# A retention layer with an int8-style gate on eight cores: VectorE's slot and the x transposes in another order, unit 0's values summed by halves

**Profile.** One profiled execution on the slowest core, in us unless ns is written; L12 is line 12 of the kernel. 1 busy time (PEld: TensorE's weight loads), 2 busy tenths in 40 slices (PEclk: granted clock), 3 DMA queues, 4 the chain that ended last, 5 costly groups with the idle time before them and its releaser, 6 DMA issues.

```text
span 643.6 us, 12570 instructions; the slowest of 8 cores (637.4 to 643.6 us)
## 1 busy us (share of the span) xinstructions
PE 597.1 (93%) x3453; PEld 311.3 (48%) x3520; DVE 356.0 (55%) x773; ACT 298.4 (46%) x806; POOL 169.5 (26%) x349
## 2 busy tenths in 40 slices
PE   1878888999999999999999999989889999999997
PEld 1444444444555555555555555545444444444443
DVE  6566664655666666666666666645543434343421
ACT  2545655555666655565555566555541212121210
POOL 2233331132222222322222222322212121313133
PEclk9989999999999999999999999999989999999999
DMA  8974311153452343533443353466711323232212
GB/s 243 327 135 140 136 51 50 49 115 84 99 122 77 82 90 79 130 83 83 103 112 84 83 130 84 118 92 117 183 21 49 116 83 114 82 116 81 82 50 81
DMA packets 24433, 66.83 MB, mean 104 GB/s; under 512 B 3120, under 2 KB 3376, under 8 KB 23984
## 3 DMA queue, kind: packets, MB, share of 16 engines
q1 hardware_dynamic: 19088, 50.80, 24.8%
q0 software_dynamic: 5136, 15.21, 14.5%
q10 hardware_dynamic: 144, 0.03, 0.0%
HBM read 64.45 MB, written 8.39 MB: 113 GB/s over the span
## 4 chain that ended last, share of the span: by engine, by line
PE 79%; DMA 7%; issue 4%; DVE 4%; ACT 2%; POOL 1%; SPq 1%; POOLq 0%; DVEq 0%; ACTq 0%
PE psP L918 28%; PE psO L1088 17%; PE psP L915 14%; PE psP L1009 8%; PE psT L873 5%; DMA zt_r<-x_tm 4%; DMA sw_r<-qk_r 2%; PE psO L962 2%; PE psO L958 2%; PE psS L983 2%; PE psC L933 1%; POOL ep L389 1%; DMA wt_r<-wvg 1%; ACT xn_r L723 1%; DVE sm L548 1%
## 5 line engine op out<-in xcount | busy, mean ns | idle before, releaser
L918 PE MATMUL psP<-wt_r,xn_r 128*128 128x512 bf16 x990 | 238.0, 381 | 3.5 <-DMA wt_r<-wvg 1.5
L918 PEld LDWEIGHTS psP<-wt_r,xn_r 128*128 128x128 bf16 x1024 | 95.1, 98 | 94.9 <-issue 3.0
L915 PE MATMUL psP<-xn_r,wt_r 128*128 128x512 bf16 x496 | 122.5, 386 | 3.6 <-ACT xn_r L723 2.9
L510 DVE SCALAR_TENSOR_TENSOR zs<-psO,ep,gs 128x256 bf16<-128x256 f32 x128 | 61.9, 484 | 115.5 <-POOL ep L389 115.1
L1088 PE MATMUL psO<-xn_r,zt_r 128*128 128x512 bf16 x499 | 113.1, 380 | 0.7
L387 POOL TENSOR_TENSOR ep<-ep 128x1 f32<-128x1 f32 x128 | 24.0, 188 | 285.6 <-DVE ep L501 285.6
L756 ACT CAST vt<-psP 128x256 bf16<-128x256 f32 x128 | 47.6, 372 | 98.9 <-PE psP L918 92.9
L1088 PEld LDWEIGHTS psO<-xn_r,zt_r 128*128 128x128 bf16 x512 | 49.7, 98 | 57.9 <-issue 1.0
L389 POOL TENSOR_TENSOR ep<-ep,sm 128x1 f32<-128x1 f32 x128 | 72.3, 565 | 18.4 <-POOL ep L387 0.2
L915 PEld LDWEIGHTS psP<-xn_r,wt_r 128*128 128x128 bf16 x512 | 49.0, 99 | 55.9 <-issue 7.0
L441 POOL TENSOR_TENSOR wt_r<-sw_r,wt_r 128x512 f32<-128x512 f32 x32 | 40.4, 1264 | 126.2 <-DVE sw_r L710 126.2
(11 more groups left out here) (70 smaller groups left out, 655.0 us busy)
## 6 DMA issues: line engine op xcount, KB each, us to landing
zt_r<-x_tm SPq DMA_DIRECT2D x16, 512.0 KB, 6.7
sw_r<-qk_r SPq DMA_DIRECT2D x64, 128.0 KB, 2.6
xs<-x_tm SPq DMA_DIRECT2D x16, 512.0 KB, 3.6
wt_r<-x_tm SPq DMA_DIRECT2D x16, 512.0 KB, 3.7
out<-wt_r SPq DMA_DIRECT2D x32, 256.0 KB, 2.0
wt_r<-wvg POOLq DMA_DIRECT2D x14, 512.0 KB, 5.5
xs<-rhsT SPq DMA_DIRECT2D x8, 512.0 KB, 3.5
xn_r<-wo POOLq DMA_DIRECT2D x4, 1024.0 KB, 11.0
```

The source lines that it names most:

```text
L510: v.scalar_tensor_tensor(zs[:, 1024 * p + 256 * i:1024 * p + 256 * i + 256], ps_o[out_bank(t)][:, 0:256], fcl[:, t % 8:t % 8 + 1], gs[:, 1 ...
L915: ins = t.matmul(b[:, 0:512], wqk[h % 2][:, c, 128 * k:128 * k + 128], xnT[:, tg, c, :], start=(c == 0), stop=(c == NC - 1))
L918: ins = t.matmul(b[:, 0:512], xnT[:, tg, c, 128 * (k - 2):128 * (k - 2) + 128], wvg[h % 2][:, c, :], start=(c == 0), stop=(c == NC - 1))
```

**Old kernel.**

- median of 3 runs: 735.49 us (646.29 to 752.97)
- profiled execution: 645.31 us
- its span (slowest of 8 cores): 643.6 us (cores 637.4 to 643.6)
- TensorE busy: 597.1 us, 93%
- VectorE busy: 356.0 us, 55%
- ScalarE busy: 298.4 us, 46%
- GpSimd busy: 169.5 us, 26%
- TensorE share of the chain that ended last: 79%

**Reference program.**

```python
xn = layernorm(x)                                   # per row, 1024 wide
q, k = xn @ wq, xn @ wk * 128 ** -0.5               # 8 heads of 128
v, g = xn @ wv, xn @ wg                             # 8 heads of 256
qr, kr = rope(q), rope(k)                           # cos and sin tables
qk = (qr @ kr.T) * decay_mask                       # causal, decaying per head
qk = qk / clip(abs(qk.sum(-1)), 1.0, None)
out = qk @ v
out = out * rsqrt(mean(out * out) + 1e-5)           # per head
s = (silu(g) * out) @ wo
# the gate: rows of xn and columns of rhs rounded to 127 steps
gate = silu(int8_matmul(xn, rhs))
y = x + s * gate
```

**Change tried.** SyncE loads x tiles 4 to 7 ahead of the second megabyte of head 0's value weights. Unit 0's value fills are summed in four PSUM banks (two of them borrowed from the outputs), first over the first half of the 1024 rows of the weights, then over the second, with the transposes of x tiles 4 to 7 between them. In units 1 to 4 each x transpose comes one fill earlier. In VectorE's slot of a unit, the side work (maximum, scale, rounding) is cut in three parts and these, the two x tiles, the floors, the z tiles and the rope stand in another order. The diff, cut to its core:

```diff
+def proj_bank(u, k):
+    return k - 2 if u == 0 and k >= 2 else k % 2        # proj_banks = psP0, psP1, psO0, psO1
-    uses = [("x", i) for i in range(4)]
+    uses = [("x", i) for i in range(8)]
...
     def sync(s):
         x_loads(s, range(4))
         s.dma_start(out=wqk_f, in_=d_wqk[0]).then_inc(s_wf[0], 16)
-        for k in range(2):
-            s.dma_start(out=wvg_f[:, 2048 * k:2048 * k + 2048], in_=d_wvg[0][:, 2048 * k:2048 * k + 2048]
-                        ).then_inc(s_wf[1 + k], 16)
+        s.dma_start(out=wvg_f[:, 0:2048], in_=d_wvg[0][:, 0:2048]).then_inc(s_wf[1], 16)
+        x_loads(s, range(4, 8))
+        s.dma_start(out=wvg_f[:, 2048:4096], in_=d_wvg[0][:, 2048:4096]).then_inc(s_wf[2], 16)
         s.dma_start(out=cs[:, 0:1024], in_=d_cs[:, 0:1024]).then_inc(s_cs[0], 16)
-        x_loads(s, range(4, 8))
...
     def gpsimd(g):
                 for i in range(4, 8):
                     rstd(i)
+                g.wait_ge(s_wf[2], 16)
                 head_wqk(g, 1)
...
             if u >= 2:
                 factor(4 * u - 5)
-            if u >= 1:
-                factor(4 * u - 4)
             if u in X_N:
                 rstd(X_N[u][0])
             if u >= 1:
+                factor(4 * u - 4)
                 factor(4 * u - 3)
...
     def vector(v):          # side_first is cut into side_first (maximum), side_scale, side_second, side_third
-        rope_cos(0)
         stats(7)
         normalise(6)
         normalise(7)
+        v.wait_ge(s_wf[2], 16)
+        v.tensor_copy(wvg[0][:, 6:8, :], wvg_f[:, 3072:4096].rearrange("p (c f) -> p c f", c=2)
+                      ).then_inc(s_cD, 1)
+        rope_cos(0)
         rope_sin(0)
...
             keys(a)
             if a >= 1:
                 floor(4 * a - 1)
+            side_first(u)
+            if xn:
+                stats(xn[0])
+            if a >= 1:
                 ztile(4 * a - 1)
             mask(4 * a + 1)
-            side_first(u)
+            side_scale(u)
+            floor(4 * a)
             if u < NU:
                 rope_cos(u)
-            floor(4 * a)
-            if xn:
-                stats(xn[0])
             mask(4 * a + 2)
             ztile(4 * a)
-            floor(4 * a + 1)
             if xn:
                 normalise(xn[0])
+            floor(4 * a + 1)
+            side_second(u)
             mask(4 * a + 3)
             ztile(4 * a + 1)
-            side_second(u)
+            side_third(u)
             if len(xn) > 1:
                 stats(xn[1])
+            floor(4 * a + 2)
             if u < NU:
                 rope_sin(u)
-            floor(4 * a + 2)
             ztile(4 * a + 2)
...
     def scalar(s):
         x_tile(3)
+        half(0, 0)
+        half(0, 1)
+        x_tile(4)
+        x_tile(5)
+        x_tile(6)
         s.wait_ge(s_wf[2], 16)
-        s.copy(wvg[0][:, 4:8, :], wvg_f[:, 2048:4096].rearrange("p (c f) -> p c f", c=4)
+        s.copy(wvg[0][:, 4:6, :], wvg_f[:, 2048:3072].rearrange("p (c f) -> p c f", c=2)
                ).then_inc(s_cA, 1)
-        for u in range(NU):
+        x_tile(7)
+        for k in range(4):
+            value_gate(0, k)
+        for u in range(1, NU):      # x_tile(X_T[u][0]) now ahead of value_gate(u, 1), X_T[u][1] ahead of (u, 2)
...
     def tensor(t):
+        def first_values(k, half):
+            b = proj_banks[proj_bank(0, k)]
+            if half == 0:
+                if proj_before(0, k):
+                    t.wait_ge(s_drn, proj_before(0, k))
+                t.wait_ge(s_cD, 2)
+            else:
+                t.wait_ge(s_cA, 2)
+                t.wait_ge(s_cD, 3)
+            for c in range(4 * half, 4 * half + 4):
+                ins = t.matmul(b[:, 0:512], xnT[:, 0, c, 128 * (k - 2):128 * (k - 2) + 128],
+                               wvg[0][:, c, :], start=(c == 0), stop=(c == NC - 1))
+            if half == 1:
+                ins.then_inc(s_fill, 1)
...
-        for u in range(NU):
+        fill(0, 0)
+        fill(0, 1)
+        x_tile(4)
+        first_values(2, 0)
+        first_values(3, 0)
+        x_tile(5)
+        first_values(4, 0)
+        first_values(5, 0)
+        x_tile(6)
+        first_values(2, 1)
+        first_values(3, 1)
+        x_tile(7)
+        first_values(4, 1)
+        first_values(5, 1)
+        for u in range(1, NU):
...
             fill(u, 2)
             tile_step(a, 1)
+            if u in X_T:
+                x_tile(X_T[u][0])
             fill(u, 3)
             tile_step(a, 2)
             if u in X_T:
-                x_tile(X_T[u][0])
+                x_tile(X_T[u][1])
             fill(u, 4)
             tile_step(a, 3)
-            if u in X_T:
-                x_tile(X_T[u][1])
             if u >= 2:
                 z_unit(u - 2)
```

More of the change, by code:

```diff
@@ L93, in out_bank_used, with proj_before @@
     return max((n for n in range(t) if out_bank(n) == out_bank(t)), default=None)
-X_T = {0: (4, 5, 6, 7), 1: (8, 9), 2: (10, 11), 3: (12, 13), 4: (14, 15)}
+def proj_bank(u, k):
+    return k - 2 if u == 0 and k >= 2 else k % 2
+def proj_before(u, k):
+    last = [6 * w + j + 1 for w in range(max(u - 1, 0), u + 1) for j in range(6)
+            if (w, j) < (u, k) and proj_bank(w, j) == proj_bank(u, k)]
+    return last[-1] if last else 0
+X_T = {1: (8, 9), 2: (10, 11), 3: (12, 13), 4: (14, 15)}
 X_N = {1: (9, 10), 2: (11, 12), 3: (13, 14), 4: (15,)}
@@ L111, in transposes_in_order @@
 def transposes_in_order():
-    uses = [("x", i) for i in range(4)]
-    for u in range(NU):
-        if u >= 1:
-            uses.append(("k", u - 1))
-        uses += [("x", i) for i in X_T.get(u, ())[:2]]
+    uses = [("x", i) for i in range(8)]
+    for u in range(1, NU):
+        uses.append(("k", u - 1))
+        uses += [("x", i) for i in X_T.get(u, ())]
         if u >= 2:
             uses.append(("z", u - 2))
-        uses += [("x", i) for i in X_T.get(u, ())[2:]]
         if rhs_block(u - 1) is not None:
@@ L228, in build_nc @@
     ps_o = [nc.alloc_psum_tensor(f"psO{k}", [128, 512], F32).ap() for k in range(3)]
+    proj_banks = ps_p + ps_o[:2]
     ps_c = nc.alloc_psum_tensor("psC", [128, 512], F32).ap()
@@ L324, in sync @@
                 s.wait_ge(s_cA, 2)
-                s.wait_ge(s_cD, 2)
+                s.wait_ge(s_cD, 3)
                 x_loads(s, range(12, 14))
@@ L548, in side_first, with side_scale @@
             step(v.reduce_max(ram, side_tile(n), axis=AX.X, apply_absolute_value=True))
+        def side_scale(u):
+            n = rhs_block(u)
+            if n is None:
+                return
             v.wait_ge(s_v, nv[0])
@@ L564, in side_second, with side_third @@
             step(v.tensor_scalar(xt, xt, ric[:, n:n + 1], None, ALU.mult))
+        def side_third(u):
+            n = rhs_block(u)
+            if u == X0 + NT:
+                row_scales()
+            if n is None:
+                return
+            xt = side_tile(n)
             dst = staging_free("r", n)
@@ L691, in vector @@
                 diagonals(1)
-            if u == X0 + NT:
-                row_scales()
             if u == NU - 2:
@@ L750, in value_gate @@
             p = u % 2
-            b = ps_p[k % 2]
+            b = proj_banks[proj_bank(u, k + 2)]
             s.wait_ge(s_fill, 6 * u + 2 + k + 1)
@@ L799, in scalar @@
             half(u, 1)
-            if a >= 0:
-                state(4 * a)
-                squares(4 * a)
+            state(4 * a)
+            squares(4 * a)
             value_gate(u, 0)
[L804 to L810, removed]
+            state(4 * a + 1)
+            squares(4 * a + 1)
             if u in X_T:
                 x_tile(X_T[u][0])
[L813 to L816, removed]
+            value_gate(u, 1)
+            state(4 * a + 2)
+            squares(4 * a + 2)
             if u in X_T:
                 x_tile(X_T[u][1])
+            value_gate(u, 2)
+            state(4 * a + 3)
+            squares(4 * a + 3)
             if u >= 2:
@@ L825, in scalar @@
             value_gate(u, 3)
-            if u == 0:
-                x_tile(6)
-                x_tile(7)
             n = rhs_block(u - 1)
@@ L893, in fill @@
             h, tg = UNITS[u]
[L894 to L897, removed]
+            b = proj_banks[proj_bank(u, k)]
+            if proj_before(u, k):
+                t.wait_ge(s_drn, proj_before(u, k))
             if tg == 0 and k == 0:
@@ L904, in fill @@
             if tg == 0 and k == 2:
[L905 to L910, removed]
+                t.wait_ge(s_wvg[h % 2], 16 * ((h + 1) // 2))
+                t.wait_ge(s_wvg2[h % 2], 16 * ((h + 1) // 2))
             if h == 0 and k == 0:
@@ L986, in tile_step @@
         def tile_step(a, i):
[L988 to L992, removed]
+            outputs(a, i)
+            state(a, i)
+            if i < 3:
+                scores(a, i + 1)
         def scale_rows(g):
@@ L1020, in tensor @@
             x_tile(i)
-        for u in range(NU):
+        fill(0, 0)
[12 more added lines that the diff above has]
```

(7 more changed lines are left out.)

**Estimate beforehand.** The prediction took TensorE to bound the kernel. Its terms, 2 (start) + 5 (units 2 to 4) + 1 (first side-work units) = 8 us off the profiled 645.31 us, gave 638 us, range 630 to 646 us.

**Outcome.** Faster: a run takes 3.0% less time than it did.

The kernel after took 627.0 us (median of 4 runs, 625.91 to 653.51). Against the kernel before the ratio is 0.9696, with a 95% interval of 0.9668 to 0.9724: 3.0% faster, some 19.6 us. Disturbed executions (735.49 and 752.97 us before, 653.51 us after) are not in the ratio. The profiled execution took 626.74 us, its span is 625.0 us on the slowest core (620.7 to 625.0). The forecast was 638 us, in a range of 630 to 646 us.

A forecast was written before the change was run, and what follows sets the result against it.

The forecast's parts named there:

- VectorE's order has almost nothing to win: From 176 to 500 us TensorE is busy 315.09 of 324.00 us, leaving almost nothing for a better order of VectorE's work.
- 1 us for all of the order's effect: First side-work units, 96 to 112 us: the split VectorE slot may return 1 us of idle TensorE there or little later.
- The start, 2 us: Unit 1 starts at 37.1 us instead of 38.35, 1.3 us, plus about 0.7 us if its slow first fill half recovers.
- Units 2 to 4, 5 us: A fill between the x-tile and z transposes sharing one bank hides three waits for ScalarE's copies, 5 us.
- The rival: VectorE's new order makes TensorE wait 0.9 us longer in each of 24 units, ending about 660 us; chance slower 0.04.

**Why the prediction was wrong.**

The main cause of the 19.6 us is the new order of VectorE's work in a unit. Alone, with the start, the loads and the x transposes left as they were, it took 634.64 us against 646.96 us: 12.3 us. Two moved statements carry nearly all of that (635.71 us against 646.87 us with only these two). For each tile VectorE computes a floor, GpSimd makes the factor for the rows' norms from it (1.13 us in which VectorE stood idle), and VectorE multiplies the output by it, the z tile, which frees the output's PSUM bank. One statement puts the side work's maximum (1.21 us) into that idle time; the other puts the sine products or the gate's drain there, by doing the third tile's floor ahead of them. Loads, unit 0 by halves and the earlier x transposes, without the new order, gave 5.4 us. The two together gave about 2 us more than the sum.

**VectorE's order has almost nothing to win, since TensorE is busy 315.09 of 324.00 us in the middle: wrong, and the failing step.** The forecast had 1 us for all of the order's effect, and alone it gave 12.3 us. For the twenty units where three output banks turn the argument was right (255.1 us before and after). But the kernel was treated as one long middle. In units 5 to 8 (from the key transposes of unit 4 to those of unit 8) two output banks turn, and the time went from 57.4 to 52.3 us, 5.1 us. In the first three of these the trace before shows TensorE waiting 1.14 or 1.15 us for a z tile, 3.4 us in all; in the fourth it waits for the weights of head 2, whose load GpSimd issues behind the factor of a third tile; in the kernel after it was issued 1.0 us earlier against TensorE's work. The forecast had read the stretches from 96 to 112 us and from 176 to 500 us: the first z tile wait lies in the one, and the other two and the wait for the weights lie between them (up to 124.8, 139.1 and 150.3 us). In the unit of the row scales and at the start of the last stage, inside the second stretch, a mask and a rounded tile stood behind a z tile that waited 1.13 us for its factor; in the slowest core's trace TensorE waited 1.50 and 2.44 us for them and then ran at the lower clock. That was 1.6 and 2.7 us on the median core.

The Trainium skill (Perfetto Trace Analysis, "Optimization Strategy") says that the same gap repeated over a stretch, on the engine that should be saturated, can mean that there is too little SBUF or PSUM for the next tile. The traces agree in part: the 1.14 us gap stood only where two banks turned, but it went with these two banks kept, by VectorE's order alone.

**The start, 2 us: right in its mechanism.** The wait for the late cast of the value weights was forecast at 2 us and measured 2.30 us; unit 1 starts at 38.03 us, not at the 37.1 us forecast, 0.3 us earlier than before. Its first fill ran at the full clock, which the forecast counted by half. In all 1.4 us up to the first key transposes, 0.6 us less than said.

**Units 2 to 4, 5 us: right in its mechanism, a little small.** A fill between the transposes took away all three waits for ScalarE's copy. With the transposes moved and VectorE's old order these units won 4.1 us, since three x tiles were then not yet normalised (2.3 us of waits); with the new order they won 6.4 us.

**The rival, a z tile held behind the reduction and the later rope costing 0.9 us in each of 24 units: nowhere.** Twenty units kept their length within 0.1 us. The reduction took the place of an idle wait, and the z tile behind it starts 1.34 us after its floor, before and after.

Beyond the 8 us forecast lie then about 4 us in units 5 to 8, 1.6 us at the row scales, 2.7 us in the last stage and 1.4 us in units 2 to 4, less 0.6 us at the start. That makes 17 us of the 17.9 us by which the median core became shorter; the slowest core, which sets the time, gained 1 to 2 us more.

**What to carry to other kernels.**

Read each regime of a kernel by its own buffers: where fewer banks turned here, a chain over three engines (VectorE, GpSimd, VectorE) that cost nothing in twenty other units stopped TensorE, and a busy share over the whole middle hid it. Read what ended each gap as well: four gaps of like length in four units had two releasers, a z tile and a load of weights. Look on the helper engine for waits in the middle of its program order (here 1.13 us for a factor) and put independent work of that length into them; moving only the early link ahead (the first tile's floor) won 1.1 us while other work still stood before the last link. And look at what follows a gap: TensorE waits of 1.50 and 2.44 us were followed by matmuls at half the clock, though one of 2.30 us in the kernel after was not.

**What the runs showed of the hardware.**

Short waits can cost the clock. Before, in the 9 us around the wait of the last stage, and in the stretch from 433 to 436 us behind the waits at the row scales (length, busy us of PE, PEld, DVE, ACT, POOL, then PEclk, DMA share, GB/s):

```profile
471.00:480.00 9.00, 6.34 (x29) 2.82 (x29) 3.81 (x7) 2.81 (x4) 1.05 (x3) 0.81 0.00 0
...
433.00:436.00 3.00, 3.00 (x9) 1.11 (x10) 1.42 (x4) 0.75 (x3) 1.05 (x4) 0.58 0.88 132
```

Ahead of the second one TensorE had worked 2.58 of 4.40 us (428.6 to 433 us) and waited 1.50 us at one go; the granted clock was 0.58 on average and 0.50 from 434 to 436 us, which is the lower level, 1.2 GHz. With the third tile's floor moved, the same place has one wait of 0.33 us and a clock of 1.00. The length of a single wait does not decide it: in the start of the kernel after, TensorE waited 2.30 us, and the clock behind it was 1.00 (33.7 to 38 us). The Trainium skill (TensorE: Matmul & The Clock Gate, "What's actually happening") names these two levels, and in its section "Wait — 56ns, not 53.3ns?" gives 426.7 ns from one 512-column matmul to the next at the lower. In the kernel before, the 7 matmuls recorded of unit 1's first fill start from 38.35 to 40.91 us, 427 ns apart, at a granted clock of 0.50 (38.35 to 40.35 us), so the trace agrees.

GpSimd's tiny steps grow beside some of VectorE's instructions. After, the first step of a factor (L397, 128x1) takes 0.19 us at 111.30 us, beside the maximum, but 0.50 us at 113.76 us, beside the cosine product of two bf16 tiles, and 0.56 us beside the scaling of a float32 tile, which reads one tile only (L581):

```profile
113.53 0.68 DVE L534 TENSOR_TENSOR t<-qk_r,cs_r 128x1024 bf16<-128x1024 bf16 x1
113.76 0.50 POOL L397 TENSOR_TENSOR ep<-ep 128x1 f32<-128x1 f32 x1 [1.57 <-DVE ep L512]
...
115.75 0.74 DVE L581 TENSOR_SCALAR xs<-xs,sm 128x1024 f32<-128x1024 f32 x1
115.98 0.56 POOL L397 TENSOR_TENSOR ep<-ep 128x1 f32<-128x1 f32 x1 [1.03 <-DVE ep L512]
```

Its mean over the kernel rose from 188 to 332 ns. This is most of the rise of GpSimd's busy time from 169.5 to 198.9 us, and TensorE does not wait for it here: from 110 to 180 us the slowest core's trace has no wait of TensorE. The Trainium skill (GPSIMD Engine Reference, "1. Specifications") says that the two engines share their SBUF interfaces and contend when VectorE's instruction is in a 2-port perf mode or has two SBUF inputs. The product has two; the scaling has one, and no trace shows its mode. That the sharing is the cause was not tried by itself.
